# A routed mixture of experts: shares carried in the rows, second mixture's weights prepared during the first, mix and conditioning interleaved

### What is the reference?

```python
# x: (32, 128, 128); eight experts and a shared one, all applied to every token (F = 512)
g, u = einsum('bsd,edf->ebsf', x, Wg), einsum('bsd,edf->ebsf', x, Wu)
expert_outs = einsum('ebsf,efd->ebsd', silu(g) * u, Wd)
x1 = (1 - sg) * einsum('be,ebsd->bsd', gating_probs, expert_outs) + sg * shared
# eight experts, top 2 of softmax(x1 @ gate_w.T), the two shares normalised (F = 448)
act = silu(einsum('th,efh->etf', x1, w1)) * einsum('th,efh->etf', x1, w3)
out = einsum('te,eth->th', rw, einsum('etf,ehf->eth', act, w2))
x2 = x + out
# conditioning: one of 64 matrices for each of the 32 samples
z = einsum('bsd,bdh->bsh', x2, W[cat_ids]) + b[cat_ids][:, None, :]
# then two layers of local attention (8 heads of 64) and a gated feed-forward block of 341
```

### What does the change do?

The first expert's split moves from GpSimd to ScalarE and VectorE, and the identity is loaded ahead of the other constants. The tiles of the first mixture go in four groups of two, with three places for split weights. The second mixture's weights are loaded in 24 pieces during the first mixture's turns, transposed on TensorE, rounded into `wbig` by ScalarE and subtracted by VectorE; the low parts go to DRAM (`low_w`). In the second mixture GpSimd loads a tile's low part from there by DMA and copies the high part. A tile has three chunks of 128 hidden units and one in which gate and up of the last 64 share one bank: 32 matmuls. The choice's small operations keep their data in PSUM, and shares are computed for each batch (by a power on GpSimd), carried in each row beside its token number, and multiplied in where the output is copied. The mix is one add, and transposes, adds and conditioning alternate over tiles; the selected conditioning matrices are loaded during the second mixture.

```diff
-        whole = EA if g + 1 < len(GROUPS) else EA - 2
+        whole = EA if g + 1 < len(GROUPS) else EA - 3
...
+    def piece(q):
+
+        return PREP_EXPERTS[q // 3], ((0, 512), (512, 384), (896, 512))[q % 3]
...
+        def store_low(q):
+            e, (at, n) = piece(q)
+            sp.wait_ge(wt_dve, q + 1)
+            sp.dma_start(low_w[e][:, at:at + n], low[:, q % 2, 0:n].bitcast(F32)).then_inc(low_stored[q % 2], 16)
+
+        sp.dma_start(cst[:, 0:P], a["consts"][:, 0:P]).then_inc(id_loaded, 16)
         load_x(0)
-        sp.dma_start(cst[:, :], a["consts"]).then_inc(cst_loaded, 16)
-        load_staged(0)
+        for k, w in enumerate(("L0_cond_Wg", "L0_cond_Wu")):
+            sp.dma_start(slot_of(0, WSLOT)[:, k * FA:(k + 1) * FA], a[w][0]).then_inc(first_loaded[k], 16)
+        sp.dma_start(slot_of(0, WSLOT)[:, 2 * FA:3 * FA].rearrange("p (c d) -> p c d", c=NCH),
+                     a["L0_cond_Wd"][0].rearrange("(c p) d -> p c d", p=CA)).then_inc(first_loaded[2], 16)
+        load_staged(1)
...
+        for b, ts in enumerate(BATCHES):
+            sp.wait_ge(rows_scattered[b], 2 * 16 * BPT * len(ts))
+        for i in range(ZR):
+            load_rows(i)
+        sp.wait_ge(idx_loaded, 16)
+        for i in range(NTILES):
+            if i + ZR < NTILES:
+                load_rows(i + ZR)
+            if i < 16:
+                with sp.Fori(2 * i, 2 * i + 2) as b:
+                    cat = sp.value_load(idx[0:1, bass.ds(b, 1)], min_val=0, max_val=NCAT - 1)
+                    sp.dma_start(sel[:, bass.ds(b * D, D)],
+                                 a["L1_cond_W"][bass.ds(cat, 1)].rearrange("o d h -> d (o h)")).then_inc(sel_loaded, 16)
+
...
-        def split_low(i):
-            at = i % 3 * WB
-            pool.wait_ge(cast_done, 3 * i + 3)
+        def load_weights(i):
+            pool.wait_ge(d_done, (NA + max(i - 2, 0)) * NCH)
             if i < EB:
-                src = i * WB
+                e = i
             else:
-                src = pool.value_load(table[0:1, 1, i - EB:i - EB + 1], min_val=0, max_val=EB - 1) * WB
-            for rows, lo, n in ((P, 0, 2 * FB), (CB, 2 * FB, NCH * D)):
-                pool.tensor_tensor(wlo[0:rows, at + lo:at + lo + n], wbig[0:rows, bass.ds(src + lo, n)],
-                                   whi[0:rows, at + lo:at + lo + n].bitcast(F32), ALU.subtract).then_inc(w_ready, 1)
+                if i == EB:
+                    pool.wait_ge(table_done, 2)
+                e = pool.value_load(table[0:1, 1, i - EB:i - EB + 1], min_val=0, max_val=EB - 1)
+            slot = slice(i % 3 * WB, (i % 3 + 1) * WB)
+            pool.dma_start(wlo[:, slot], low_w[bass.ds(e, 1)].rearrange("o p n -> p (o n)")).then_inc(low_loaded[i % 3], 16)
+            pool.tensor_copy(whi[:, slot], wbig[:, bass.ds(e * WB, WB)]).then_inc(hi_copied, 1)
...
+        def raise_behind(b):
+            n = len(samples[b])
+            pool.wait_ge(behind_ready, b + 1)
+            at_least(pool, shares, b)
+            pool.tensor_tensor(power[:, 0:n], euler[:, 0:1].to_broadcast([P, n]), behind[:, 0:n], ALU.pow)\
+                .then_inc(share_exp, 1)
...
-        pool.wait_ge(wt_dve, EB)
-        split_low(0)
-        split_low(1)
-        for i in range(NTILES):
-            if i:
-                scatter_y(i - 1)
+            if n == NA - 3:
+                raise_behind(LB - 1)
+        scatter(LB - 1, 1)
+        scatter(LB - 1, 2)
+        raise_behind(LB)
+        scatter(LB - 1, 3)
+        for j in range(BPT):
+            scatter(LB, j)
+        for q in range(2):
+            pool.wait_ge(low_stored[q], 16 * 3 * EB // 2)
...
+        def transpose_w(q, n):
+            pe.wait_ge(raw_loaded[q % 2], raw_count(q))
+            bank_x(n)
+            for j in range(piece(q)[1][1] // P):
+                mm = pe.transpose(ps[:, X, j * P:(j + 1) * P], raw[:, q % 2, j * P:(j + 1) * P], ident)
+            mm.then_inc(wt_ready, 1)
...
+        def rows_up(i, c):
+
+            n = NA + i
+            v, base, cur = n * NCH + c, i % 3 * WB, slice(i % 2 * TILE, (i % 2 + 1) * TILE)
+            if c < 3:
+                for at, bank, free, done in ((0, G[c % 2], s_ready, g_ready), (384, U[c % 2], lo_ready, u_ready)):
+                    at_least(pe, free, v - 1)
+                    cols = slice(base + at + c * P, base + at + (c + 1) * P)
+                    three(ps[:, bank, :], wlo, rh[:, cur], rl[:, cur], cols, P, True, True).then_inc(done, 1)
+            else:
+                at_least(pe, lo_ready, v - 1)
+                three(ps[:, U[1], :], wlo, rh[:, cur], rl[:, cur], slice(base + 768, base + 896), P, True, True)\
+                    .then_inc(u_ready, 1)
+
+        def rows_down(i, c):
+
+            n = NA + i
+            v, base, out = n * NCH + c, i % 3 * WB, ps[:, O_B[n % 2], :]
+            if c == 0:
+                at_least(pe, yT_done, i - 1)
+            pe.wait_ge(lo_ready, v + 1)
+            cols = slice(base + 896 + c * D, base + 896 + (c + 1) * D)
+            if c < 3:
+                three(out, wlo, hh[:, c, :], hl[:, c, :], cols, P, c == 0, False).then_inc(d_done, 1)
+            else:
+                pe.matmul(out, whi[:, cols], hh[:, 3, :], start=False, stop=False)
+                pe.matmul(out, wlo[64:P, cols], hh[64:P, 3, :], start=False, stop=True).then_inc(d_done, 1)
...
+        def high_w(q):
+            e, (at, n) = piece(q)
+            act.wait_ge(wt_ready, q + 1)
+            if q == 15:
+                act.wait_ge(zero_stored, 16 * FILLS)
+            act.activation(wbig[:, e * WB + at:e * WB + at + n].bitcast(F32R), ps[:, X, 0:n], ACT.Copy).then_inc(wt_act, 1)
...
+        def rows_silu(i, c):
+            n = NA + i
+            v = n * NCH + c
+            if c < 3:
+                act.wait_ge(g_ready, NA * NCH + 3 * i + c + 1)
+                at_least(act, h_ready, v - 1)
+                act.activation(s_buf[:, c % 2, :], ps[:, G[c % 2], :], ACT.Silu).then_inc(s_ready, 1)
             else:
-                src = act.value_load(table[0:1, 1, i - EB:i - EB + 1], min_val=0, max_val=EB - 1) * WB
-            act.activation(whi[0:rows, at + lo:at + lo + n], wbig[0:rows, bass.ds(src + lo, n)], ACT.Copy)\
-                .then_inc(cast_done, 1)
+                act.wait_ge(u_ready, v + 1)
+                at_least(act, h_ready, v - 1)
+                act.activation(s_buf[64:P, 1, :], ps[0:64, U[1], :], ACT.Silu).then_inc(s_ready, 1)
+
...
+        def low_part(q):
+            e, (at, n) = piece(q)
+            dve.wait_ge(wt_act, q + 1)
+            at_least(dve, low_stored[q % 2], 16 * (q // 2))
+            dve.tensor_tensor(low[:, q % 2, 0:n], ps[:, X, 0:n], wbig[:, e * WB + at:e * WB + at + n], ALU.subtract)\
+                .then_inc(wt_dve, 1)
 
...
-                then(dve.tensor_copy(lg[:, 0:n, :], ps[:, R, 0:n * EB].rearrange("p (b e) -> p b e", e=EB)))
-            if 1 <= k <= 5:
-                first_largest(e1, lg, n, 0, k - 1)
+            if k < 5:
...
+        def name_rows(b, k):
...
+            part = [zrow[:, m, rows, D + 1:ROW].rearrange("p b o -> p (b o)") for m in range(2)]
...
+            if k == 1:
+                dve.wait_ge(share_exp, b + 1)
+                then(dve.tensor_scalar(part[1], power[:, 0:n], 1.0, None, ALU.add))
+            if k == 2:
+                then(dve.reciprocal(part[0], part[1]))
+            if k == 3:
+                dve.tensor_tensor(part[1], part[0], power[:, 0:n], ALU.mult).then_inc(shares, 1)
...
+            dve.tensor_tensor(yrow[:, i % 2].rearrange("p (q d) -> p q d", d=D),
+                              ps[:, Y, :].rearrange("p (q d) -> p q d", d=D),
+                              zr[:, i % ZR, :, D + 1:ROW].to_broadcast([P, BPT, D]), ALU.mult).then_inc(yrow_done, 1)
 
...
-GROUPS = ((0, 1, 2), (3, 4, 5), (6, 7))
-BATCHES = ((0, 1, 2), (3, 4, 5), (6,), (7,))
-ZS = 3 * BPT
-ROW = D + 1
+
+GROUPS = ((0, 1), (2, 3), (4, 5), (6, 7))
+BATCHES = ((0, 1), (2, 3), (4, 5), (6,), (7,))
+PREP = (9, 11, 13, 14, 15, 16, 17, 27, 29, 31, 32, 33, 34, 35, 45, 47, 49, 50, 51, 52, 53, 63, 64, 65)
+PREP_EXPERTS = (3, 4, 5, 6, 7, 0, 1, 2)
+ZS = 2 * BPT
...
+        def condition(g):
+            pe.wait_ge(mix_added, g + 1)
             at_least(pe, z_done, g - 1)
...
+        pe.wait_ge(sel_loaded, 16 * NB)
+        for g in range(NT):
+            pe.wait_ge(mixed, g + 1)
+            at_least(pe, mix_added, g - 1)
+            for j in range(BPT):
+                mm = pe.transpose(ps[:, MIX_T[g % 2], j * S:(j + 1) * S], qkn[:, g % 2 * TILE + j * S:g % 2 * TILE + (j + 1) * S],
+                                  ident)
+            mm.then_inc(mix_t, 1)
+            if g:
+                condition(g - 1)
+        condition(NT - 1)
+        pe.wait_ge(layers_loaded, LAYER_LOADS)
...
+                load_y(g + 4)
+            act.wait_ge(z_mm, g + 1)
+            for j in range(BPT):
+                b = g * BPT + j
```

(255 more changed lines are left out.)

408 lines of the change are left out of this document (182 added, 226 removed).

### What does the profiler show before the change?

How to read it: one execution, slowest core, us unless ns; L and a number is a source line. 1 busy time by engine, 2 the same in 40 slices (tenths; PEclk the granted TensorE clock), 3 DMA queues, 4 the chain that set the end, 5 groups by cost and what they waited for, 6 DMA issues and landing times. The chain is left out here.

```text
span 1759.0 us, 27364 instructions
## 1 busy us (share of the span) xinstructions
PE 1575.7 (90%) x8315; PEld 1163.5 (66%) x8315; DVE 1285.8 (73%) x1912; ACT 1068.0 (61%) x2566; POOL 923.2 (52%) x543
## 2 busy tenths in 40 slices
PE   4999899998999986999982589999879699999788
PEld 3887788886887874777761457777624367777533
DVE  4777777777777755677764499999753699999643
ACT  3555455554555543777760289989742498998542
POOL 3332323383334755577761388888400688888201
PEclk9999999998999997999995799999999899999999
DMA  6123121021011115122135000000100000000001
GB/s 211 66 106 114 60 113 37 19 72 38 19 37 55 54 50 142 32 59 58 57 124 142 17 19 30 30 36 30 37 1 0 12 24 36 30 33 33 25 6 42
DMA packets 86813, 92.53 MB, mean 53 GB/s; under 512 B 11034, under 2 KB 67204, under 8 KB 85444
## 3 DMA queue, kind: packets, MB, share of 16 engines
q1 hardware_dynamic: 73284, 76.98, 13.5%
q0 software_dynamic: 4992, 10.27, 1.8%
q10 hardware_dynamic: 8448, 4.20, 0.9%
HBM read 45.11 MB, written 29.53 MB: 42 GB/s over the span
## 5 line engine op out<-in xcount | busy, mean ns | idle before, releaser
L560 ACT ACTIVATE hh<-ps 128x512 fp32r<-128x512 f32 (+1 forms) x380 | 226.9, 597 | 286.4 <-DVE ps L674 286.4
L681 DVE TENSOR_TENSOR hl<-ps,hh 128x512 fp32r<-128x512 f32 (+1 forms) x380 | 262.6, 691 | 180.5 <-ACT hh L560 173.4
L386 PE MATMUL ps<-xh,whi 128*128 128x512 f32 (+1 forms) x760 | 310.1, 408 | 41.6 <-DVE hl L681 16.8
L386 PE MATMUL ps<-xh,wlo 128*128 128x512 f32 (+1 forms) x760 | 301.3, 397 | 0.0
L386 PE MATMUL ps<-xl,whi 128*128 128x512 f32 (+1 forms) x760 | 301.3, 396 | 0.0
L674 DVE TENSOR_TENSOR ps<-s_buf,ps 128x512 f32<-128x512 f32 (+1 forms) x380 | 263.4, 693 | 50.2 <-PE ps L386 45.7
L553 ACT ACTIVATE s_buf<-ps 128x512 f32<-128x512 f32 (+1 forms) x380 | 227.1, 598 | 43.4 <-PE ps L386 41.3
L318 POOL TENSOR_TENSOR zT<-zT,m_buf 128x512 f32<-128x512 f32 x64 | 82.8, 1293 | 308.2 <-DVE m_buf L688 308.0
L1082 POOL TENSOR_TENSOR rot<-t 128x1024 f32<-128x1024 f32 x64 | 151.3, 2363 | 158.2 <-DVE t L1362 150.7
L1085 POOL TENSOR_TENSOR rr<-ss,minus_half 128x16 f32<-128x16 f32 x64 | 186.3, 2910 | 42.0 <-DVE ss L1388 41.5
L1270 ACT ACTIVATE prob<-sm,nmax 128x128 f32<-128x128 f32 x512 | 198.4, 390 | 2.0 <-DVE nmax L1381 0.6
(11 more groups left out here) (173 smaller groups left out, 2963.9 us busy)
## 6 DMA issues: line engine op xcount, KB each, us to landing
slot_rows<-wbig SPq DMA_DIRECT2D x10, 1677.0 KB, 8.0
vst<-v_all SPq DMA_DIRECT2D x64, 256.0 KB, 2.3
stage<-L_cond_Wg SPq DMA_DIRECT2D x24, 256.0 KB, 2.7
stage<-L_cond_Wu SPq DMA_DIRECT2D x24, 256.0 KB, 3.0
stage<-L_cond_Wd SPq DMA_DIRECT2D x24, 256.0 KB, 4.1
stage<-slot_rows SPq DMA_DIRECT2D x23, 258.0 KB, 2.8
stage<-L_ffn_w SPq DMA_DIRECT2D x24, 224.0 KB, 4.1
zT<-y_rows ACTq DMA_DIRECT2D x16, 256.0 KB, 4.6
```

Of the source, the lines that this page charges most:

```text
L386: mm = pe.matmul(ps[0:cw, bank, :], lhs[:, cols], rhs[:, tokens], start=(k == 0), stop=(k == 2))
L560: act.activation(hh[0:cw, c, :], ps[0:cw, U[c % 2], :], ACT.Copy).then_inc(hi_ready, 1)
L681: dve.tensor_tensor(hl[0:cw, c, :], ps[0:cw, U[c % 2], :], hh[0:cw, c, :].bitcast(F32), ALU.subtract).then_inc(lo_ready, 1)
```

### How long did it take before?

| What | us |
|---|---|
| time, median of three (range) | 1758.15 (1753.44 to 1758.56) |
| profiled execution: time, span | 1760.88, 1759.0 |
| last matmul of the first mixture's last turn starts | 666.92 |
| last transpose of the second mixture's weights starts | 695.25 |
| busy between 740 and 900 (160 us): TensorE, VectorE, ScalarE, GpSimd | 160.0, 115.2, 125.5, 124.1 |
| busy between 920 and 940 (20 us): TensorE, VectorE, ScalarE, GpSimd | 1.2, 4.4, 0.9, 6.5 |
| starts of two following 512-column matmuls at full clock, apart | 0.23 |
| granted TensorE clock: 70 to 640, 680 to 700, 940 to 980 | 0.97 to 0.98, 0.62, 0.50 |

### What was expected?

The prediction took TensorE to be full in the first mixture and GpSimd's loop to pace the second too. Its terms, 13 - 12 + 5 + 0 + 28, gave 34 us gained: 1724 us, range 1698 to 1750.

### Faster or slower?

The edit saved 1.1% of the run time.

The changed kernel takes 1736.94 us (median of four, 1734.07 to 1741.10) against 1758.36 us, 21 us faster; the ratio estimated from all runs is 0.9886, 95% interval 0.9858 to 0.9914. The forecast was 1724 us (1698 to 1750). Of its five terms the first mixture came out with the other sign and the second mixture, put at nothing, as a loss of 17 us.

| Stretch | before, us | after, us | difference | forecast |
|---|---|---|---|---|
| start to the first matmul of a turn | 22.6 | 8.5 | -14.1 | -13 |
| first mixture, to its last matmul's end | 644.7 | 641.3 | -3.4 | +12 |
| between, to the second mixture's first matmul | 34.7 | 32.2 | -2.5 | -5 |
| second mixture, 23 tiles | 216.7 | 233.7 | +17.0 | 0 |
| to the first attention matmul | 69.4 | 47.3 | -22.1 | -28 |

The account below looks back on a forecast made before the run.

Parts of the forecast that it names:

- Start: Up to the first matmul, at 22.59 us before: with x split on ScalarE and VectorE, about 9 us; gain 13 us.
- First mixture: The 72 turns: moved-in weight pieces add 88 transposes, about 10 us of TensorE, plus VectorE operations; loss 12 us.
- the 72 turns keep TensorE full: First mixture: premise that TensorE has no idle time there, behind the forecast loss of 12 us.
- Between: Gap before the second mixture: without weight loads and transposes, 30 us after the last turn instead of 35; gain 5 us.
- the eight that were counted: Stretch between the mixtures: eight scatters counted on the way from logits to row load, within the estimated 30 us.
- Second mixture: The stretch from 702.02 to 918.72 us: a tile stays at 9.4 us, 8.4 to 10.5 possible; no change.
- That can take back the four matmuls: Second mixture: the low part's load, 5 us against 3.4, can cancel the 0.9 us of TensorE saved per tile.
- Mix and conditioning: From 918.72 to 988.16 us: one add a tile, interleaving and early loads of selected weights; gain 28 us.
- the 41 us that it left for the stretch: Mix and conditioning, up to the attention: about 41 us of 69 forecast to remain.
- Layers: The attention layers from 988 us on: forecast not to change.

### Why was the prediction right and where it was wrong?

**Main cause.** The kernel is 21 us faster because three gains outweigh two losses, by the profiles. The gains are about 26 us in the first mixture from splitting the transposed tiles of x straight from PSUM, 22 us between the last tile of the second mixture and the attention, and 14 us at the start. The losses are some 23 us that the rest of the change costs in the first mixture (the second mixture's weights prepared there in 24 pieces, one more batch of the router's choice), and 17 us by which the second mixture got slower although each of its tiles has four matmuls fewer. The first gain is shown by putting back the split of x from its copy in SBUF for seven of eight tiles: 1764.4 us instead of 1736.9, slower than the kernel before. The last loss is shown by loading the weights' low parts ahead of the scatters of the outputs: 1706.5 us.

**That the total came near is in part luck.** The forecast was 1724 us, measured were 1737. The first mixture came out 15 us better than its term and the second 17 us worse, and the two misses nearly cancel. What is left is mostly the mix (a gain 6 us smaller), the stretch between (2.5 us smaller) and the layers (2.9 us longer).

**Start: forecast a gain of 13 us, measured 14.1.** The first matmul moved from 22.59 to 8.49 us. The forecast's count, three loads and a few operations of 0.6 to 0.7 us, held. Seen in the traces; no run undid it.

**First mixture: forecast a loss of 12 us, measured a gain of 3.4.** The failed step is the premise that the 72 turns keep TensorE full: the sum counted the added work (88 transposes, an operation of VectorE a piece, one more choice) and nothing that the change takes away. TensorE's waits in the kernel before were left out. Five of them, 3.00 us each, stood behind the subtraction that splits a tile of x: it took 3.67 us at the median, each time while GpSimd's subtraction of the expert's weights ran beside it, and 0.69 us in the two tiles without. The changed kernel subtracts straight from PSUM, and all eight take 0.68 us, one of them inside a subtraction of GpSimd. This trace agrees with the Trainium skill, "SBUF — State Buffer", section "Who interferes with whom": a VectorE instruction with two SBUF inputs contends with a GpSimd instruction that reads SBUF, and one with at most one SBUF input, outside the modes that use both ports, doesn't. With the x tiles split from SBUF again the first mixture took 667.7 us, 23 us more than before: so the pieces and the choice cost more than the 12 us forecast, even if some 3 us of it go to a sixth slow x tile. One wait of the kernel before went besides, for weights that GpSimd split behind a row of scatters:

```profile
634.67 0.80 PE L386 MATMUL ps<-xh,whi 128*128 128x512 f32 x1 [5.42 <-POOL wlo L298]
```

How the 23 us divide was not measured apart. The 88 transposes are some 8 us, an estimate from 0.36 us for four of them in the trace. Two waits of TensorE of 4.63 and 4.34 us belong to it too, in which VectorE stood until an earlier low part had been stored, which the sum had not reckoned with. VectorE's timeline of the changed kernel shows the first:

```profile
152.86 0.56 DVE L771 TENSOR_TENSOR low<-ps,wbig 128x384 fp32r<-128x384 f32 x1 [6.01 <-DMA low_w<-low]
```

**Between: forecast a gain of 5 us, measured 2.5.** In two further profiles, of the runs that load ahead and that condition after the mix, this stretch took 30.0 us instead of 32.2, which is the forecast. But the reading behind it was off, as the gathered rows stood close behind the weights in the kernel before: TensorE waited for them after the weights' last transpose, and from there to the second mixture's first matmul it took 3.0 us, where it takes 2.8 us now.

```profile
699.00 1.09 PE L507 MATMUL ps<-cst,stage 128*128 128x128 f32 x4 [3.15 <-DMA stage<-slot_rows]
...
679.21 1.09 PE L607 MATMUL ps<-cst,stage 128*128 128x128 f32 x4 [19.46 <-DMA stage<-slot_rows]
```

The rows come after sixteen scatters on GpSimd and not after the eight that were counted. What moved is the end of these scatters: 21.2 us after the last turn's last matmul (670.94 us), where it was 25.1 us (692.38 us). Why they end earlier was not tried.

**Second mixture: forecast no change, measured a loss of 17 us.** The mechanism was named: the low part's load stands behind the scatters on GpSimd. The size of the load was near too, 4.6 us against an estimate of 5. The failed step is the balance "That can take back the four matmuls", which set the longer load against the 0.9 us that TensorE saves in a tile and put the tile at 9.4 us again. Once the tile waits for the load, the shorter chain of matmuls is worth nothing, and the scatters and the load set the pace; at the profile's 10.16 us a tile instead of 9.4 the loss is 17 us. The tile at 10.16 lay inside the stated 8.4 to 10.5. With the load ahead of the scatters a tile took 8.85 us, and of the 0.9 us a tile some 0.6 came out. The Trainium skill, "DMA: Bandwidth & Descriptors", section "Anatomy of one DMA — SWDGE (gpsimd) path", fits a DMA from this queue as 2.0 us plus bytes over 436 GB/s, an estimate of 3.7 us for 704 KB; the trace measured 4.6 us, and that decides.

**Mix and conditioning: forecast a gain of 28 us, measured 22.** One add instead of three operations, with two buffers and two banks in turn, took the mix itself from 27.9 to 11.6 us. That is read from the run that conditions after the mix; the three operations were not put back by themselves. Alternating took another 7 us, in part by a higher granted clock: that run is 8.3 us slower than the changed kernel. The forecast gave the 41 us that it left for the stretch without a breakdown; 47.3 were measured. What stands against the gains is the lead-in, with the small constants of the second block (scales, biases, category numbers). Before, they came after the mix and cost 10.4 us there. Now their loads start at 930.15 us, when the last scatter is done, and VectorE, which prepares tables from them ahead of the first add, waits for them:

```profile
943.21 0.17 DVE L1568 CAST cat_f<-catb 64x32 f32<-64x32 int32 x1 [25.51 <-DMA b<-L_ffn_b]
```

From the last tile's matmul to the first mixed tile's transposes it now takes 945.69 - 915.63 = 30.1 us, before 937.81 - 918.72 = 19.1 us. So the constants' new place won nothing; loading them during the second mixture was not tried.

**Layers.** They took 2.9 us more, with no change in their work, and 1.1 to 1.3 us more in the profiles of the three experiments. The first four 512-column matmuls took 3.56 us together at a granted clock of 0.54, close to the lower level (0.50, 1.2 GHz); before they took 1.96 us, and 1.96 us at 1.00 (2.4 GHz) in the run with the load ahead of the scatters. So some 1.6 of the 2.9 us are the clock there; where the rest comes from stays open.

### What carries over to other kernels?

Before work is moved into a stretch, read that stretch's waits, not only its busy share: here waits of 3 us, with the lower clock behind some of them, were worth 26 us, as much as the work that moved in cost. A load that an engine issues behind other work in its queue arrives that much later, so a load with free buffers goes ahead of that work; swapping two lines was worth 30 us. Fewer matmuls a tile pay only as long as nothing else sets the tile's pace.

### What did the runs show of the hardware that was not expected?

A VectorE subtraction of 128x512 with both operands in SBUF took 3.67 us beside a 3.46 us GpSimd subtraction that had started 0.34 us earlier, and 0.69 us without one beside it. With one operand in PSUM it took 0.68 us, also inside a GpSimd subtraction (at 19.50 us of the changed kernel).

A wait can cost more than itself: when x was split from its copy in SBUF again, six waits of 3.00 us were added, the first mixture grew by 26.4 us, and the granted clock between 160 and 360 us was 0.95 instead of 0.98 to 1.00. After the wait that ends at 108.63 us the first matmul took 0.80 us and the granted clock was 0.50 up to 111 us; after the one that ends at 130.53 us it took 0.50 us, at a granted clock of 1.00. So not every wait is followed by the lower clock.

A 704 KB load issued by GpSimd took 0.59 us of the engine and landed after 4.6 us at the median.
